# A fused attention and expert kernel on one core: one order of attention groups for all engines, 32-query local blocks, and both masks as bias products on TensorE

## The chip, the cores and the metric

The kernel runs on one core of one Trainium2 chip. The metric is the device time of one launch in microseconds (us), the median of three runs. The profile shows one execution on the same core.

## The reference, cut to what matters

Four sequences of 512 tokens with 128 features go through two attention layers with residuals, a layer norm, a mixture of eight experts (two per token) and a second layer norm. This is the part that the change touches (B, S = 4, 512; H, KVH, HD = 16, 4, 8; WIN = 32):

```python
def sdpa(q, k, v, mask):
    scores = jnp.einsum('bhqd,bhkd->bhqk', q, k) / np.sqrt(HD)
    scores = jnp.where(mask, scores, -1e+30)
    probs = jax.nn.softmax(scores, axis=-1)
    return jnp.einsum('bhqk,bhkd->bhqd', probs, v)

# layer 0, global: K and V from a latent of 32, 4 heads of K and V for 16 of Q
q, k = qk_norm(rope(q, 1e6)), qk_norm(rope(k, 1e6)); mask = i[:, None] >= i[None, :]
# layer 1, local: the same heads, base 1e4
diff = i[:, None] - i[None, :]; mask = (diff >= 0) & (diff < WIN)

x = x + global_latent_attn(rmsnorm(x, norm1_w), ...)
x = x + local_gqa_attn(rmsnorm(x, norm2_w), ...)
x = layernorm(hidden + x); x = layernorm(x + experts(x))
```

## The kernel before, in words

**Engines and order.** The program is written out by hand for each engine (PE is TensorE, ACT ScalarE, DVE VectorE, POOL GpSimd, SP the engine that issues most DMAs). Each engine runs its instructions in order, and semaphores tie them. The four sequences ("batches") are numbered by a pass `it` (0, 1) and a half `u` (0, 1), and each half has its own buffers.

**A batch's way.** `first_layer`: project the tokens (L577), copy the projection out (ACT), rotate, normalise and split into f16 pieces (DVE), turn queries and keys (L592, L602) and copy them out (ACT L922, DVE). Then global attention. `second_layer`: turn the outputs (L701), normalise (DVE), turn (L709), project (L717), add the residual, turn (L563), and the same preparation for local attention. Then local attention, `finish` (L701, L709, L717, residual, layer norm) and `route` (turn L725, router L733, choice on DVE, ranks L743, scatter of the rows by POOL, L514). After the last batch come 39 tiles of expert work (L835 to L853) and the final norm.

**Global attention.** Scores stand with keys on 128 rows of output. A group holds 1024 columns of `ps_s`, two heads of keys with 512 columns each; `parts1(k)` gives its parts, and a causal part only has the queries from its key tile on. Each product has 32 rows of contraction (one head's four f16 terms of 8), so two heads lie on different rows of TensorE (L621). ACT takes the exponential of a group (L958) into one of six `probs` buffers. POOL sets the triangle of the diagonal tile to zero (`masks`, L504). Two groups make a "quad", for which the value products (L641, 128 rows by 32 columns, f32) run when POOL is done. Of five quads, two have one part of 512 columns per head, two have parts of 128 and 384, one has two of 256.

**Local attention.** Eight groups per batch, each of 64 queries of all 16 heads against 128 keys. For each of four key heads a product of a window bias of 256 columns with the identity (L625) opens the sum, and a product of 256 columns over all 128 rows (L627), with keys padded by zeros in `kT2`, closes it. Values: L657.

**What sets the order.** `attend(it, l, u, beside)` goes through one batch of one layer, and the tables `BESIDE_01` and so on say at which half-quad a step of another batch runs beside it. Each engine follows the same tables. The order is global 0, global 1, local 0, local 1, global 2, global 3, local 2, local 3. PE waits at `score` for the exponential two groups back, at a value product for POOL (global) or ACT (local).

Of the kernel before, what the change touches and what calls it, by code (L numbers as in the profile page):

```python
# [39 lines left out]
P = 128  # L40
D = 128
# [19 lines left out]
PAD = 64  # L61
BLK = 64
MB = S // BLK
# [8 lines left out]
GROUPS = (20, MB)  # L72
QUADS = GROUPS[0] // 2
UNITS = (QUADS, MB)
# [13 lines left out]
def window_bias():  # L88

    key = np.arange(P)[:, None] - BLK  # L90
    diff = np.arange(BLK)[None, :] - key
    block = np.where((diff >= 0) & (diff < WIN), 0.0, MASKED).astype(np.float16)
    return np.ascontiguousarray(np.broadcast_to(block[:, None, :], (P, REP, BLK)).reshape(P, REP * BLK))
# [85 lines left out]
def block_program(nc: bass.Bass, x_tok, x_feat, w_qkv1, w_kv_down_t, w_kv_up, w_qkv2, wo, norm_w,  # L179
# [4 lines left out]
    with ExitStack() as ctx:  # L184
# [10 lines left out]


# [4 lines left out]
        window_sb = sb("window_sb", [P, REP * BLK], F16)  # L201
# [17 lines left out]
        x_in = [sb(f"x_in{u}", [P, QT, D]) for u in range(HALVES)]  # L219
        xT = [[sb(f"xT{l}_{u}", [P, S]) for u in range(HALVES)] for l in range(2)]  # L220
# [13 lines left out]
        rot = sb("rot", [P, QT, NH, HD])  # L234
        qk16 = [sb(f"qk16_{u}", [P, QT, NH, TERMS, HD], F16) for u in range(HALVES)]
        qT = [sb(f"qT{u}", [P, REP, S], F16) for u in range(HALVES)]
        kT1 = [sb(f"kT1_{u}", [P, S], F16) for u in range(HALVES)]
        kT2 = [sb(f"kT2_{u}", [P, KVH, PAD + S], F16) for u in range(HALVES)]
        v1 = [sb(f"v1_{u}", [P, QT, KVH, 2, HW]) for u in range(HALVES)]
        v2 = [sb(f"v2_{u}", [P, MB, KVH, HW]) for u in range(HALVES)]  # L240
        PN = 6
        probs = [sb(f"probs{n}", [P, 1024]) for n in range(PN)]
        o_sb = [[sb(f"o_sb{l}_{n}", [P, S]) for n in range((2, QT)[l])] for l in range(2)]
        rden = sb("rden", [P, QT * H])
        on = sb("on", [P, QT, D])
        oT = sb("oT", [P, S])
# [23 lines left out]
        x_loaded = [Event(sem(f"x_loaded{u}"), 32) for u in range(HALVES)]  # L270
        qkv_ready = events("qkv_ready", 2, 2)
        raw_ready = events("raw_ready", 2, 2)
        sq_ready = events("sq_ready", 2, 2)
        arg_ready = events("arg_ready", 1, 1, start=1)
        ln_ready = events("ln_ready", 1, 1)
        guess_ready = events("guess_ready", 1, 1)
        inv_ready = events("inv_ready", 1, 1)
        v_ready = events("v_ready", 1, 1, start=1)
        split_ready = events("split_ready", 1, 1, start=1)
        turned = events("turned", 3, 3)  # L280
        qT_a = events("qT_a", 1, 1)
        qT_b = events("qT_b", 1, 1)
        kT_ready = events("kT_ready", 1, 1)
        scores = Event(sem("scores"), 2 * sum(GROUPS))
        exped = Event(sem("exped"), 2 * sum(GROUPS), start=1)
        masked = [Event(sem(f"masked{u}"), GROUPS[0]) for u in range(HALVES)]
        pv = Event(sem("pv"), 2 * sum(UNITS), start=1)

        o_out = [[Event(sem(f"o_out{l}_{u}"), (2, QT)[l], start=l) for u in range(HALVES)] for l in range(2)]

        o_turned = [[Event(sem(f"o_turned{l}_{u}"), (2, QT)[l], start=l) for u in range(HALVES)] for l in range(2)]
        on_part = events("on_part", 2, 4)
# [27 lines left out]


        first = {(0, 0): 0, (0, 1): GROUPS[0], (1, 0): 2 * GROUPS[0], (1, 1): 2 * GROUPS[0] + GROUPS[1]}
        first_unit = {(0, 0): 0, (0, 1): UNITS[0], (1, 0): 2 * UNITS[0], (1, 1): 2 * UNITS[0] + UNITS[1]}
        LAG = 3
        LAG_QUADS = 2
# [54 lines left out]
        def diagonals(g, k):  # L380

            step, width = ((512, P), (512, 2 * P), (256, P))[(0, 1, 0, 1, 2)[k % 5]]
            tri = probs[g % PN][:, :].rearrange("p (h n) -> p h n", n=step)[:, :, 0:width]
            return tri, [[0, 1024 // step], [0, width // P], [1, P]]
# [1137 lines left out]
```

## Time and profile before

| | us |
|---|---|
| median of 3 runs (lowest, highest) | 435.74 (434.38, 438.86) |
| the profiled execution's own time | 435.25 |
| its span, first to last instruction | 433.5 |
| PE busy in the span | 309.5 |
| ACT busy | 197.4 |
| DVE busy | 220.6 |
| POOL busy | 133.0 |
| granted TensorE clock, mean (1.0 is 2.4 GHz) | 0.877 |

Busy times are shares of the whole span, over stages with different limits. A matmul's end is modelled, so PE's work is better read from the distance between starts. "128*32 128x256 f32" is a product with 128 rows of contraction and 32 columns of output, 256 columns wide, in f32.

### The profile page before, as it was taken

What the parts mean: (1) busy time and instruction counts of PE and PEld (TensorE: products, weight loads), DVE (VectorE), ACT (ScalarE), POOL (GpSimd) and SP (SyncE); (2) the same over time, 40 slices, a digit from 0 to 9 for tenths busy, and PEclk for the clock granted to TensorE, in tenths of its full rate; (3) what the DMA queues carried; (4) which work ended last, traced back from release to release, by engine and by line L of the source; (5) the groups of instructions that cost most, each with busy time, mean ns of one, the idle gap of its engine ahead of it and who ended that gap; (6) DMA issues with size and microseconds to landing.
All of it is one profiled execution on the core that took longest, in us unless ns stands there. A gap on an engine that the chain in (4) does not pass through costs nothing. (4 is left out here: it accounts for less than half of the span.)

```text
span 433.5 us, 8836 instructions
## 1 busy us (share of the span) xinstructions
PE 309.5 (71%) x2759; PEld 222.2 (51%) x2760; DVE 220.6 (51%) x673; ACT 197.4 (46%) x303; POOL 133.0 (31%) x178
## 2 busy tenths in 40 slices
PE   3269887787785886887787873009999999999400
PEld 2132442554553243442545642008999999999300
DVE  3744338565654655668565465812444444444265
ACT  3089798464654962478463730102332333332103
POOL 9035336000001631237760033420333333333220
PEclk9988999998996888589998995556999999999855
DMA  6999710010000000000110000062778777776153
GB/s 193 271 318 274 172 50 0 2 50 0 2 2 1 2 0 2 1 2 2 56 45 2 1 20 31 28 233 67 236 236 239 228 237 234 238 237 184 29 191 97
DMA packets 39597, 45.63 MB, mean 105 GB/s; under 512 B 3472, under 2 KB 32704, under 8 KB 39440
## 3 DMA queue, kind: packets, MB, share of 16 engines
q1 hardware_dynamic: 36640, 37.88, 31.4%
q0 software_dynamic: 2640, 7.25, 4.7%
q8 instruction: 17, 0.28, 0.3%
q10 hardware_dynamic: 288, 0.11, 0.1%
q14 instruction: 12, 0.10, 0.1%
HBM read 30.21 MB, written 15.03 MB: 104 GB/s over the span
## 5 line engine op out<-in xcount | busy, mean ns | idle before, releaser
L958 ACT ACTIVATE probs<-ps_s 128x1024 f32<-128x1024 f32 x112 | 109.6, 1025 | 39.0 <-PE ps_s L627 20.1
L504 POOL TENSOR_SCALAR_AFFINE_SELECT probs<-probs 128x512 f32<-128x512 f32 (+1 forms) x80 | 50.9, 640 | 135.7 <-ACT probs L958 135.2
L844 PE MATMUL ps_s<-by_sin,staged 128*128 128x128 f32 x624 | 78.3, 281 | 0.0
L844 PEld LDWEIGHTS ps_s<-by_sin,staged 128*128 128x128 f32 x624 | 75.2, 197 | 0.0
L536 POOL DMA_INDIRECT expert_rows<-probs,idu x39 | 37.3, 957 | 86.1 <-DVE idu L1402 71.5
L1398 DVE TENSOR_TENSOR probs<-probs,ps_s 128x512 f32<-128x512 f32 x39 | 26.8, 687 | 53.8 <-PE ps_s L844 48.7
L1044 ACT ACTIVATE probs<-ps_s 128x512 f32<-128x512 f32 x39 | 23.3, 597 | 60.5 <-PE ps_s L844 60.5
L641 PE MATMUL ps_o<-probs,v 128*32 128x256 f32 (+3 forms) x512 | 47.9, 486 | 0.9 <-POOL probs L504 0.9
L514 POOL DMA_INDIRECT routed_rows<-x,slot x32 | 31.6, 987 | 49.2 <-issue 49.2
L853 PE MATMUL ps_w<-mlp_down_sb,probs 128*128 x312 | 41.3, 275 | 0.7 <-DVE probs L1408 0.7
L621 PE MATMUL ps_s<-qT,kT 32*128 32x384 f16 (+3 forms) x256 | 31.8, 342 | 11.0 <-ACT probs L958 9.3
L853 PEld LDWEIGHTS ps_w<-mlp_down_sb,probs 128*128 128x128 f32 x312 | 37.9, 192 | 0.9 <-issue 0.9
L625 PE MATMUL ps_s<-window_sb,half_sb 128*128 128x256 f16 x128 | 29.8, 274 | 11.1 <-ACT probs L958 5.9
L621 PEld LDWEIGHTS ps_s<-qT,kT 32*128 32x128 f16 x256 | 8.1, 95 | 46.4 <-ACT probs L958 36.6
L627 PE MATMUL ps_s<-qT,kT 128*128 128x256 f16 x128 | 29.6, 273 | 0.0
L1050 ACT COPY by_sin<-ps_w 128x128 f32<-128x128 f32 x39 | 10.3, 265 | 35.4 <-PE ps_w L860 19.8
L625 PEld LDWEIGHTS ps_s<-window_sb,half_sb 128*128 128x128 f16 x128 | 12.5, 97 | 20.6 <-issue 11.9
L1408 DVE TENSOR_SCALAR probs<-ps_w,mean_w 128x128 f32<-128x128 f32 x39 | 13.7, 351 | 14.5 <-PE ps_w L853 14.5
L657 PE MATMUL ps_o<-probs,v 128*32 128x256 f32 x256 | 21.0, 417 | 0.0
L592 PE MATMUL ps_w<-half_sb,qk 128*128 128x128 f16 x128 | 10.8, 252 | 13.3 <-issue 13.3
L701 PE MATMUL ps_w<-eye_sb,o_sb 128*128 128x128 f32 x96 | 14.6, 302 | 7.7 <-DVE on L1199 5.4
L641 PEld LDWEIGHTS ps_o<-probs,v 128*32 128x32 f32 x512 | 12.7, 114 | 12.6 <-issue 8.1
(190 smaller groups left out, 412.9 us busy)
## 6 DMA issues: line engine op xcount, KB each, us to landing
staged<-in_experts SPq DMA_DIRECT2D x39, 512.0 KB
routed_rows<-pad_rows SPq DMA_DIRECT2D x8, 1122.0 KB, 13.2
by_cos<-routed_rows SPq DMA_DIRECT2D x39, 66.0 KB, 2.3
mlp_down_sb<-in_down_t POOLq DMA_DIRECT2D x1, 2048.0 KB, 13.0
v<-expert_rows SPq DMA_DIRECT2D x4, 512.0 KB, 5.6
x_in<-in_x_tok SPq DMA_DIRECT2D x4, 256.0 KB, 2.9
xT<-in_x_feat SPq DMA_DIRECT2D x4, 256.0 KB, 3.5
expert_rows<-probs,idu POOLq DMA_INDIRECT x39
```

The source lines that it names most:

```text
L504: nc.gpsimd.affine_select(out=tri, in_=tri, compare_op=ALU.is_ge, fill=0.0, base=0, pattern=pattern, channel_multiplier=-1).then_inc(maske ...
L514: nc.gpsimd.indirect_dma_start(rows, bass.IndirectOffsetOnAxis(ap=slot[u][:, k, t:t + 1], axis=0), x1[it * HALVES + u][:, t, :], None).the ...
L536: nc.gpsimd.indirect_dma_start(parts, bass.IndirectOffsetOnAxis(ap=idu[n][:, 0:1], axis=0), ys[n], None).then_inc(placed[n], 16)
L621: last = nc.tensor.matmul(ps_s[:, g % 2, 512 * h + off:512 * h + off + width], kT1[u][rows_j, P * kt:P * kt + P], qT[u][rows_j, c, P * kt: ...
L625: nc.tensor.matmul(ps_s[:, g % 2, 256 * j:256 * j + 256], eye16, window_sb[:, 0:REP * BLK], start=True, stop=False)
L627: last = nc.tensor.matmul(ps_s[:, g % 2, 256 * j:256 * j + 256], kT2[u][:, j, BLK * n:BLK * n + P], qT[u][:, :, BLK * n:BLK * n + BLK], st ...
L641: last = nc.tensor.matmul(ps_o[32 * j:32 * j + HW, bank, P * kt:S], v1[u][:, kt, j, c % 2, :], probs[(g + j // 2) % PN][:, col:col + width ...
L844: last = nc.tensor.matmul(ps_s[:, turn % 2, col:col + P], staged[turn][:, col:col + P], xsT[turn % 2], start=True, stop=True)
L853: last = nc.tensor.matmul(ps_w[:, 1, 0:D], hid[n][:, P * f:P * f + P], mlp_down_sb[:, bass.ds(e * (FC * D) + f * D, D)], start=(f == 0), s ...
L958: nc.scalar.activation(probs[g % PN][:, :], ps_s[:, g % 2, :], ACT.Exp, scale=SCALE).then_inc(exped.sem, 1)
L1044: nc.scalar.activation(sg[n], ps_s[:, n, 0:F], ACT.Silu).then_inc(silu_ready, 1)
L1398: nc.vector.tensor_tensor(hid[n], sg[n], ps_s[:, n, F:2 * F], ALU.mult).then_inc(hid_ready, 1)
```

## The change

- One list, `TIMELINE`, orders quads of both layers for all engines: global 0, global 1, local 0, global 2, local 1, global 3, local 2, then five empty places, local 3, seven empty places. Value products follow two places behind (`LAG`). The tables `FIRST`, `SECOND`, `FINISH`, `ROUTE` place the steps at half-places 0 to 119.
- The triangle of a causal part becomes a product of a 128*128 bias with the identity, added to the scores in `ps_s`. POOL's `masks` go. Value products wait for ACT in place of POOL.
- A local quad holds 8 blocks of 32 queries for all 16 heads, each against 64 keys, two blocks side by side in the rows of one tile. A head gets a bias product of 512 columns, and then eight products of 128 columns, 32 rows by 64 columns of TensorE. There are 16 local groups in place of 32, so 96 exponentials in place of 112.
- `kT2` padded with zeros per head becomes one `kT` per layer and half; `qT`, `kT`, `rot`, `on` and `oT` get a buffer per layer, and `x_in` and the layer 0 `xT` one per batch, all loaded at the start.

```diff
-GROUPS = (20, MB)
-QUADS = GROUPS[0] // 2
-UNITS = (QUADS, MB)
+QUADS = (10, 2)
+LAG = 2
+TIMELINE = ([(0, 0, k) for k in range(10)] + [(0, 1, k) for k in range(10)] + [(1, 0, k) for k in range(2)]
+            + [(0, 2, k) for k in range(10)] + [(1, 1, k) for k in range(2)]
+            + [(0, 3, k) for k in range(10)] + [(1, 2, k) for k in range(2)] + [None] * 5
+            + [(1, 3, k) for k in range(2)] + [None] * 7)
+ORDER = [quad for quad in TIMELINE if quad is not None]
...
-            def masks(it, u):
-
-                for n in range(GROUPS[0]):
-                    g = first[0, u] + n
...
-                    nc.gpsimd.affine_select(out=tri, in_=tri, compare_op=ALU.is_ge, fill=0.0, base=0,
-                                            pattern=pattern, channel_multiplier=-1).then_inc(masked[u].sem, 1)
...
+            def score(n):
+                l, b, k = ORDER[n // 2]
...
+                pe.wait_ge(exped.sem, exped.at(0, max(n - 1, 0)))
+                for h in range(2):
+                    j = 2 * (n % 2) + h
+                    rows_j = slice(HW * j, HW * j + HW)
                     if l == 0:
-                        for kt, c, off, width in parts1(n // 2):
-                            for h in range(2):
...
-                                last = nc.tensor.matmul(ps_s[:, g % 2, 512 * h + off:512 * h + off + width],
-                                                        kT1[u][rows_j, P * kt:P * kt + P], qT[u][rows_j, c, P * kt:S], start=True, stop=True)
+                        for kt, c, off, width in parts1(k):
+                            nc.tensor.matmul(ps_s[:, n % 2, 512 * h + off:512 * h + off + width],
+                                             kT[0][u][rows_j, PAD + P * kt:PAD + P * kt + P], qT[0][u][rows_j, c, P * kt:S], start=True, stop=False, skip_group_check=True)
+                            last = nc.tensor.matmul(ps_s[:, n % 2, 512 * h + off:512 * h + off + P], eye16, window_sb[:, P:2 * P],
+                                                    start=False, stop=True, skip_group_check=True)
                     else:
-                        for j in range(KVH):
-                            nc.tensor.matmul(ps_s[:, g % 2, 256 * j:256 * j + 256], eye16, window_sb[:, 0:REP * BLK],
-                                             start=True, stop=False)
...
+                        each_query = eye16[:, 0:PAD].unsqueeze(1).broadcast_to((P, 512 // PAD, PAD))
+                        nc.tensor.matmul(ps_s[:, n % 2, 512 * h:512 * h + 512], window_sb[:, 0:P], each_query,
+                                         start=True, stop=False, skip_group_check=True)
+                        for half_no in range(2):
+                            keys = slice(HALF * half_no, HALF * half_no + HALF)
+                            for piece in range(4):
...
+                                last = nc.tensor.matmul(ps_s[keys, n % 2, col:col + P], kT[1][u][rows_j, at:at + HALF],
+                                                        qT[1][u][rows_j, :, at:at + PAD], start=False, stop=(piece == 3),
+                                                        skip_group_check=True)
+                last.then_inc(scores, 1)
...
+            for i, quad in enumerate(TIMELINE):
+                if quad is not None:
+                    score(2 * quads_to[quad] - 2)
+                for work in beside:
+                    work(2 * i)
+                if quad is not None:
+                    score(2 * quads_to[quad] - 1)
+                if i >= LAG and TIMELINE[i - LAG] is not None:
+                    value(quads_to[TIMELINE[i - LAG]] - 1)
+                for work in beside:
+                    work(2 * i + 1)
...
+FIRST = {1: (0, 5, 12, 14), 2: (20, 24, 28, 29), 3: (44, 48, 53, 54)}
+SECOND = {0: (15, 24, 26, 28, 29, 31, 34, 38, 39), 1: (35, 48, 50, 53, 54, 56, 59, 62, 63),
+          2: (59, 72, 74, 76, 77, 79, 82, 86, 87), 3: (83, 92, 93, 94, 95, 96, 98, 100, 101)}
```

**PE, global attention of batch 0, third to fifth quad.** Before: key scores (L621) of two heads stand behind each other, then values (L641):

```order
L621 MATMUL ps_s<-qT,kT_0 128x256 x8
L641 MATMUL ps_o<-probs,v_0 32x512 x4
L621 MATMUL ps_s<-qT,kT_0 128x512 x4
L641 MATMUL ps_o<-probs,v_0 32x128 x4
L641 MATMUL ps_o<-probs,v_0 32x384 x4
L621 MATMUL ps_s<-qT,kT_0 128x128 x2
L621 MATMUL ps_s<-qT,kT_0 128x384 x2
```

After, a quad earlier (L594 is a key score, L596 the bias, L629 the values):

```order
L594 MATMUL ps_s<-qT_0,kT_0 128x512
L596 MATMUL ps_s<-window_sb,half_sb 128x128
L629 MATMUL ps_o<-probs,v_0 32x512 x4
L594 MATMUL ps_s<-qT_0,kT_0 128x128
L596 MATMUL ps_s<-window_sb,half_sb 128x128
L594 MATMUL ps_s<-qT_0,kT_0 128x384
```

A bias product now stands between any two key scores.

**PE, the entry into local attention of batch 0.** Before: the turns of queries and keys (L592, L602), values of a global quad, then a window product (L625) and a key product (L627), four such pairs in a group:

```order
L592 MATMUL ps_w<-half_sb,qk_0 128x128 x16
L641 MATMUL ps_o<-probs,v_1 32x128 x4
L641 MATMUL ps_o<-probs,v_1 32x384 x4
L602 MATMUL ps_w<-half_sb,qk_0 128x128 x4
L641 MATMUL ps_o<-probs,v_1 32x256 x8
L625 MATMUL ps_s<-window_sb,half_sb 128x256
L627 MATMUL ps_s<-qT,kT_0 128x256
```

After (L578 turns the keys, L600 is the window product, L608 the key products, and the last two rows repeat for each head):

```order
L594 MATMUL ps_s<-qT_1,kT_1 128x256
L596 MATMUL ps_s<-window_sb,half_sb 128x128
L629 MATMUL ps_o<-probs,v_1 32x512 x4
L578 MATMUL ps_w<-half_sb,qk_0 128x128 x4
L600 MATMUL ps_s<-half_sb,window_sb 128x512
L608 MATMUL ps_s<-qT_0,kT_0 64x128 x8
```

Each head now has one window product and eight products of half the array's columns, of another shape, and the last two quads of global batch 1 take their values among the local scores.

**ACT, a preparation for local attention.** Before, from the copy of the projection (L908) to the copy of the turned queries (L922) for `u` = 0 of the second pass:

```order
L908 COPY raw<-ps_w 128x384 x2
L910 ACTIVATE sq<-raw 128x640
L958 ACTIVATE probs<-ps_s 128x1024 x6
L915 ACTIVATE inv<-ms 128x84
L917 ACTIVATE inv<-inv 128x84
L958 ACTIVATE probs<-ps_s 128x1024 x5
L922 COPY qT<-ps_w 128x4x256
```

After, the same steps for batch 0 (L863 the projection, L895 the exponentials, L877 the queries):

```order
L863 COPY raw<-ps_w 128x384 x2
L865 ACTIVATE sq<-raw 128x640
L895 ACTIVATE probs<-ps_s 128x1024 x3
L870 ACTIVATE inv<-ms 128x84
L872 ACTIVATE inv<-inv 128x84
L895 ACTIVATE probs<-ps_s 128x1024 x4
L877 COPY qT_0<-ps_w 128x4x256
```

Seven exponentials stand between the two copies, where eleven stood.

## Rows read from the trace of the kernel before

**Rows 1.** Busy times by stretch: us, then PE, PEld, DVE, ACT, POOL busy, clock, DMA

```profile
22.00:80.00 58.00, 46.96 (x467) 19.30 (x468) 29.27 (x60) 46.23 (x57) 24.91 (x40) 0.94 0.60 151
...
127.60:208.00 80.40, 61.45 (x530) 29.72 (x526) 48.63 (x160) 49.65 (x66) 28.86 (x43) 0.81 0.01 3
...
234.00:255.50 21.50, 18.59 (x181) 12.54 (x179) 10.02 (x53) 11.12 (x16) 0.16 (x1) 1.00 0.01 2
```

**Rows 2.** The page's costliest groups: busy, mean ns, idle before and its releaser

```profile
L958 ACT ACTIVATE probs<-ps_s 128x1024 f32<-128x1024 f32 x112 | 109.6, 1025 | 39.0 <-PE ps_s L627 20.1
L504 POOL TENSOR_SCALAR_AFFINE_SELECT probs<-probs 128x512 f32<-128x512 f32 (+1 forms) x80 | 50.9, 640 | 135.7 <-ACT probs L958 135.2
...
L641 PE MATMUL ps_o<-probs,v 128*32 128x256 f32 (+3 forms) x512 | 47.9, 486 | 0.9 <-POOL probs L504 0.9
```

**Rows 3.** Timeline of PE in global attention, batch 0: start, length in us

```profile
39.39 0.39 PE L621 MATMUL ps_s<-qT,kT 32*128 32x128 f16 x4 [0.26 <-ACT probs L958]
39.71 1.07 PE L641 MATMUL ps_o<-probs,v 128*32 128x256 f32 x16
40.71 0.90 PE L621 MATMUL ps_s<-qT,kT 32*128 32x512 f16 x4
...
45.87 0.40 PE L602 MATMUL ps_w<-half_sb,qk 128*128 128x128 f16 x4
46.19 0.39 PE L621 MATMUL ps_s<-qT,kT 32*128 32x256 f16 x4
```

**Rows 4.** Timeline of PE in local attention of batch 2

```profile
219.47 0.28 PE L625 MATMUL ps_s<-window_sb,half_sb 128*128 128x256 f16 x1
219.59 0.27 PE L627 MATMUL ps_s<-qT,kT 128*128 128x256 f16 x1
219.70 0.27 PE L625 MATMUL ps_s<-window_sb,half_sb 128*128 128x256 f16 x1
...
221.02 0.28 PE L625 MATMUL ps_s<-window_sb,half_sb 128*128 128x256 f16 x1
```

**Rows 5.** Timeline of PE, the steps of batch 0 beside global attention

```profile
51.27 1.09 PE L701 MATMUL ps_w<-eye_sb,o_sb 128*128 128x128 f32 x8 [0.55 <-DVE o_sb L1181]
...
53.75 0.66 PE L709 MATMUL ps_w<-eye_sb,on 128*128 128x128 f32 x4 [0.62 <-DVE on L1188]
...
56.44 1.16 PE L717 MATMUL ps_w<-wo_sb,oT 128*128 128x128 f32 x8
...
60.69 1.57 PE L577 MATMUL ps_w<-wqkv,xT 128*128 128x192 f32 x8
```

**Rows 6.** Busy times by stretch, where the clock falls (columns of rows 1)

```profile
30.00:35.00 5.00, 5.00 (x38) 1.13 (x40) 3.64 (x10) 4.10 (x6) 2.38 (x4) 0.50 1.23 276
...
127.50:132.00 4.50, 1.58 (x17) 0.95 (x10) 3.59 (x21) 1.83 (x5) 0.42 (x1) 1.00 0.00 0
132.00:137.50 5.50, 4.79 (x17) 4.02 (x18) 1.21 (x6) 2.02 (x3) 0.42 (x1) 0.50 0.00 0
```

**Rows 7.** Timeline of PE at a granted clock of 0.5

```profile
160.44 0.60 PE L621 MATMUL ps_s<-qT,kT 32*128 32x256 f16 x4
160.98 1.11 PE L709 MATMUL ps_w<-eye_sb,on 128*128 128x128 f32 x4
162.03 0.61 PE L621 MATMUL ps_s<-qT,kT 32*128 32x256 f16 x4
162.56 1.94 PE L641 MATMUL ps_o<-probs,v 128*32 128x512 f32 x8
164.43 1.86 PE L717 MATMUL ps_w<-wo_sb,oT 128*128 128x128 f32 x7
```

**Rows 8.** Timeline of PE at the corners of attention

```profile
22.41 0.61 PE L621 MATMUL ps_s<-qT,kT 32*128 32x512 f16 x2 [0.72 <-ACT qT L922]
...
206.80 1.07 PE L641 MATMUL ps_o<-probs,v 128*32 128x256 f32 x16
...
233.90 0.27 PE L625 MATMUL ps_s<-window_sb,half_sb 128*128 128x256 f16 x1 [1.50 <-DVE kT L1171]
...
254.83 0.64 PE L657 MATMUL ps_o<-probs,v 128*32 128x256 f32 x8
```

More of the change, by code:

```diff
@@ L694, in turn_outputs @@
+                last.then_inc(pv.sem, 1)
+                if ends:
+                    o[bank].lend(o_out[l][u], it, (k // 5 if l == 0 else k) + 1)
+                    uses[0] += 1
+            def turn_outputs(it, l, u):
+                for n in range(2):
                     pe.wait_ge(o_out[l][u].sem, o_out[l][u].at(it, (2, n + 1)[l]))
-                    w[n % 2].wait_free(pe)
+                    w[n].wait_free(pe)
                     for k in range(4):
@@ L978, in _, with first_layer @@
             act.sem_inc(exped.sem, 1)
[L979 to L982 removed]
+            def first_layer(b, steps):
+                it, u = divmod(b, HALVES)
                 def work(n):
@@ L1226, in residual2, with first_result @@
                 tell(dve, nc.vector.scalar_tensor_tensor(out=var, in0=gap, scalar=0.25, in1=var, op0=ALU.mult, op1=ALU.add), zarg_ready[u], it, 1)
+            def first_result(chain, it, u):
+                mean, gap, var, root = (ln_s[:, n, :] for n in range(4))
                 dve.wait_ge(zguess_ready[u].sem, zguess_ready[u].at(it, 1))
@@ new lines, in finish, with work, route @@
+            def finish(b, steps):
+                it, u = divmod(b, HALVES)
+                def work(n):
+                    if n == steps[2]:
+                        normalise(chain, it, 1, u)
+                    if n == steps[4]:
+                        residual2(chain, it, u)
+                    if n == steps[5]:
+                        first_result(chain, it, u)
+                return work
+            def route(b, steps):
+                it, u = divmod(b, HALVES)
+                def work(n):
+                    if n == steps[0]:
+                        take_logits(chain, it, u)
+                        choose(chain, it, u)
+                    if n == steps[1]:
+                        take_ranks(chain, it, u)
+                        place(chain, it, u)
+                        add_weights(chain, it, u)
+                return work
@@ L1349, in _ @@
+            beside = ([second_layer(b, SECOND[b]) for b in range(B)] + [first_layer(b, FIRST[b]) for b in range(1, B)]
+                      + [finish(b, FINISH[b]) for b in range(B)] + [route(b, ROUTE[b]) for b in range(B)])
+            for n in range(len(ALONE)):
+                first_layer(0, ALONE)(n)
+            for n in range(2 * len(TIMELINE)):
+                for work in beside:
+                    work(n)
             after_loop = chain.base + chain.n
```

607 lines of the change are left out of this document (243 added, 364 removed).

## The prediction

> **What bounds the kernel now.** First read the stretches of the span [rows 1]. Attention with the work beside it runs from 22.4 us, where the first score product starts, to 255.5 us, where the last local value product ends [rows 8]. Routing, experts and the end, the other 180 us, are not touched: what the change is worth is how far that 255.5 moves. In attention no engine is full. PE is busy 47.0 of 58.0 us in the first two global batches and 61.5 of 80.4 us in the next two [rows 1]. Then the page's groups [rows 2]: 112 exponentials of 1.03 us on ACT, 80 triangular masks of 0.64 us on POOL, and the value products wait only 0.9 us for POOL in all, so the masks are hidden already. A group of four global heads ("quad", two exponentials) has a pace of 2.05 us on ACT.
>
> What PE itself needs is read from starts, because the busy figure holds modelled ends [rows 3]. Four score products of 128, 128, 384 and 384 columns start at 39.39 (a row shows its first form), the value products behind them at 39.71. At a granted clock of 1.0 (2.4 GHz), 256 f16 columns take 0.107 us: full-array products of 256 columns start 0.11 us apart [rows 4]. Serially those 1024 columns would need 0.43 us; they took 0.32, so two heads on different 32 rows run side by side (0.213 us), and 0.107 us is left for the change of shape from 32*128 to 128*32. The same remainder stands between 128*128 and 32*128: four products of 128 columns from 45.87 (0.213 us), the next shape at 46.19, again 0.107 us over. Where the shape stays, as between window and key products, nothing is lost [rows 4]. So each change of shape costs 0.107 us. The values of a quad take 1.00 us from 39.71 to 40.71, their own change out included.
>
> PE today, per quad: two times 0.213, a change, 1.00, together 1.53 us, for 40 quads 61 us. Global attention is thus paced by ACT and waits, and PE has slack.
>
> **The change, part by part.** *Causal bias.* The masks of POOL go (80 times 0.64 us, worth at most the 0.9 us of waits). In their place, behind each part of each head's scores stands a 128*128 product of 128 columns. It costs 0.053 us of columns, but it makes two changes of shape and it parts the two heads that ran side by side. A 512-column head costs 0.213 + 0.053 + 2 x 0.107 = 0.48 us. Of five quads two have four such heads: 1.92 + 1.00 = 2.92 us. The other three have eight parts of 256 columns on average: 8 x (0.107 + 0.053 + 0.214) = 2.99, with values 3.99 us. The mean is 3.56 us, for 40 quads 142.5 us against 61. That is above ACT's 2.05, so PE sets the pace, and all of the slack goes first.
>
> *Local blocks.* Now a group of 64 queries costs 1.55 us (219.47 to 221.02, [rows 4]), 32 of them 49.6 us. After: per head a window product of 512 columns (0.213), eight of 128 columns on 32*64 at 0.056 each (0.053 for the columns, and the 3 ns by which the products of 256 in [rows 4] exceed 0.107; 0.45), two changes: 0.88; four heads 3.5, values 1.0 (half of the columns of two groups in twice the products): 4.5 us for a quad, eight of them 36 us. 32*64 is not in this trace. If its two halves ran side by side a quad would cost 3.6 us; if weight loads of 0.1 us stood open before each product, 7.5 us. I take 4.5, since the loads between products of one shape are hidden in [rows 3, 4]. Sixteen exponentials fewer (16.4 us of ACT) pay only where ACT is late, which it no longer is.
>
> *Order.* Up to the last value of the last global batch (207.9 us now, [rows 8]) PE has: 40 quads 142.5, two local batches 4 x 4.5 = 18, and the steps beside [rows 5, 3]: a first preparation 2.8 us (projection 1.50, queries 16 x 0.056 + change, keys 0.32), a second 6.1 (output turns 1.02, turn 0.6, projection 1.1, turn 0.6, and the 2.8 of before), a finish 2.7, a route 2.0. Three, three, two and one of them are 34.1 us. So 22.4 + 142.5 + 18 + 34.1 = 217.0 us without any wait, against 207.9: +9.1 us. By the same prices PE needed 144 us of the 207.9 before: 64 us were slack, and the change adds 73.
>
> *Waits and clock.* The steps stand at fixed places, and PE waits in order. Between the projection of a batch and its query turn DVE and ACT work in series; in ACT's order 11 exponentials stand there now, at 1.03 us each or more, and 7 after, at the 1.8 us of half a quad on PE. So the steps meet their data about as now or slightly earlier. I put 10 us for such waits: seven query turns of about 1.5 us. The bounds are 0 and 25, well under the 64 us that waits and ACT's pace take now. The granted clock falls to 0.5 (1.2 GHz) after thin stretches: PE was busy 1.58 of 4.50 us ahead of 132, and then ran 5.5 us at 0.50 [rows 6]. At that level [rows 7] four 256-column products in pairs (0.43) and a change take 0.54 us, four f32 turns of 0.213 and the change back 1.05: the two changes are 0.31 us together. Values take 1.87. A quad is then (2 x (4 x 0.844 + 1.87) + 3 x (1.71 + 8 x 0.417 + 1.87)) / 5 = 6.2 us, 2.7 us more than at full clock. Four such quads: +11 us. The bounds are none, and all of one stage pair (20 quads, +54).
>
> *Tail.* From the last global value to the first local score of the last batch 26.0 us pass (207.9 to 233.9), a chain over DVE, ACT and PE that stays. Local attention of that batch took 21.5 us, to 255.5 [rows 1, 8]. After: four score halves of 1.75, an exponential 1.03, values 1.0, a route 2.0, a wait 1: 12 us, so -9.5 (only -4 at half clock).
>
> *Loads.* Two more batches of tokens are loaded ahead of the fill of the routed rows; PE's first score does not wait for them. I take 0, up to +4. SP has no other work there. POOL's shorter queue changes nothing: scatters are issued behind slots that come at the same place of the tail.
>
> Sum against the profiled execution: 435.25 + 9.1 + 10 + 11 - 9.5 = 456 us. The median before is 435.74, the same within what a measurement tells (about 1%).
>
> **A rule against the rows.** The rows show 0.107 us at each change of shape. The Trainium skill, TensorE: Matmul & The Clock Gate, section Back-to-back issue gap, gives an isolated matmul N / 2.4 + 2.5 ns. By that formula a quad's scores would be 1.1 to 1.3 us in place of 1.9 to 3.0, and the sum about 406. By the rows' changes it is 456. The Trainium skill, TensorEngine Tiling (Array Packing), section Key Properties, says that a change of the tiling mode, unlike a change of the tile within it, drains the engine; by that rule the forecast stands, and this trace agrees with 0.107 us where the shape changes between bursts. No row of before shows a single product between two changes.
>
> **Rivals.** (1) *The clock stays low.* Once at 0.50, alternating shapes leave much of PE's time empty, and the stretches that brought the clock back (132 to 137.5, PE 4.79 of 5.50 busy) were dense. A global quad is not, so the fall may last for some 20 quads instead of 4: 456 + 16 x 2.7 = 499 us. For: the falls at 30 and 132 both stand in global stages. Against: PE will wait less often. (2) *The alternation is cheap*, faster than before. A change of shape might cost less when a burst is a single product that writes the same bank, or the 0.107 might be a wait at a group's edge. Then 512 changes in global scores and 32 in local ones ahead of 217 us lose 0.107 each, -58 us; ACT's pace and its waits (2.05 against a PE quad of 2.2) give some back, about 8: 406 us. It decides from 0.067 us a change: below that the kernel is faster. Against: every pair of shapes in the rows pays it, whoever was waited for. (3) *It evens out*: PE never waits for a step and the clock never falls, so the 10 and the 11 us are absent: 435 us. For: PE has more queued work in every stage. Against: PE was busy only 81 and 76% of the global stages of [rows 1], with steps that wait in order, and those steps stay.
>
> **Numbers.** The bound by changes of shape, with short falls: 0.56, at 456, own range 440 to 478. Low clock for long: 0.24, 480 to 520. Cheap alternation: 0.13, 395 to 428. Even: 0.07, 430 to 440. The range takes 430 to 505, which leaves out most of the cheap case and the end of the low-clock one. Faster by over 1%: 0.15; within: 0.06; slower: 0.79.
>
> **What would show it.** In the profile after, a score row and its bias row alternate, and from one score to the next of the same head stand 0.37 us for 256 columns; 0.16 us would be rival 2. A quad takes 3.5 us or more and ACT's exponentials wait for PE at most of the 96. The clock column shows long 0.50 in global stages for rival 1. The last global value ends near 238 us, the last batch's local scores start 26 us later, and the last local value ends 12 us after that. The forecast is wrong if the drain differs in alternation, if 32*64 products open their loads, or if the steps' waits are far from 10 us.

## The result, and the profile after

The changed kernel takes 536.25 us (median of 4 runs, 529.34 to 538.21), the kernel before 435.06 (4 runs beside it): 1.236 times as long, 95% interval 1.227 to 1.245. The forecast was 456 us, with a range that ended at 505. The profiled execution has a span of 534.4 us (before 433.5) and a mean granted clock of 0.701 (before 0.877). Some executions of a kernel run slower as a whole, and the ratios and their intervals leave these out, which is why some experiments below come with a median and the spread of their runs alone.

The stretches that answer to [rows 1], and local attention of the last batch (us, busy PE, PEld, DVE, ACT, POOL, clock, DMA):

```profile
22.00:80.00 58.00, 57.65 (x257) 20.92 (x258) 10.18 (x24) 24.10 (x28) 0.00 (x0) 0.53 0.66 162
127.60:208.00 80.40, 76.88 (x497) 35.97 (x496) 29.41 (x70) 35.22 (x45) 0.00 (x0) 0.66 0.00 1
340.00:358.00 18.00, 15.84 (x155) 9.91 (x155) 6.68 (x38) 5.74 (x10) 1.26 (x2) 0.50 0.01 3
```

From 22 to 80 us PE is "busy" for 57.65 of 58 us, yet issues 257 products where it issued 467, at a mean clock of 0.53 instead of 0.94. The costliest ACT group, from the page, answers to [rows 2]:

```profile
L895 ACT ACTIVATE probs<-ps_s 128x1024 f32<-128x1024 f32 x96 | 98.2, 1024 | 157.8 <-PE ps_s L596 120.7
```

The exponentials cost as much each as before (1024 ns), but ACT now sits idle 157.8 us ahead of them, 120.7 of it for the bias product L596. PE sets the pace of the global stages, as forecast. Its timeline answers to [rows 3] where the granted clock is 1.0 (start, length):

```profile
120.71 0.33 PE L594 MATMUL ps_s<-qT,kT 32*128 32x384 f16 x1
120.97 0.23 PE L596 MATMUL ps_s<-window_sb,half_sb 128*128 128x128 f16 x1
121.14 0.22 PE L594 MATMUL ps_s<-qT,kT 32*128 32x128 f16 x1
121.29 0.23 PE L596 MATMUL ps_s<-window_sb,half_sb 128*128 128x128 f16 x1
121.45 0.33 PE L594 MATMUL ps_s<-qT,kT 32*128 32x384 f16 x1
...
131.26 0.28 PE L594 MATMUL ps_s<-qT,kT 32*128 32x256 f16 x1
131.47 0.23 PE L596 MATMUL ps_s<-window_sb,half_sb 128*128 128x128 f16 x1
131.64 0.28 PE L594 MATMUL ps_s<-qT,kT 32*128 32x256 f16 x1
```

From start to start a 256-column score and its bias take 0.38 us (131.26 to 131.64; 0.37 was forecast): 0.16 of columns and two changes of shape at 0.11. Where the clock is at 0.50 the same alternation, and local attention of the last batch with its corners ([rows 4, 8] before), read:

```profile
49.53 0.60 PE L594 MATMUL ps_s<-qT,kT 32*128 32x512 f16 x1
50.07 0.29 PE L596 MATMUL ps_s<-window_sb,half_sb 128*128 128x128 f16 x1
50.29 0.60 PE L594 MATMUL ps_s<-qT,kT 32*128 32x512 f16 x1
...
308.72 1.51 PE L629 MATMUL ps_o<-probs,v 128*32 128x256 f32 x12
...
340.28 0.58 PE L600 MATMUL ps_s<-half_sb,window_sb 128*128 128x512 f16 x1 [0.72 <-DVE kT L1110]
340.79 0.64 PE L608 MATMUL ps_s<-qT,kT 32*64 32x128 f16 x8
341.37 0.61 PE L600 MATMUL ps_s<-half_sb,window_sb 128*128 128x512 f16 x1
...
354.22 3.64 PE L637 MATMUL ps_o<-probs,v 128*32 128x128 f32 x64
```

A 512-column head takes 0.76 us there: 0.53 of columns, and 0.23 left for two changes. A change of shape thus costs about 0.11 us at either clock, where the columns double. How a whole quad scales is read from PE, from the start of one quad's first score to the start of the next one's; first two quads at the high level, then two at the low one:

```profile
124.37 0.38 PE L594 MATMUL ps_s<-qT,kT 32*128 32x512 f16 x1
...
127.28 0.22 PE L594 MATMUL ps_s<-qT,kT 32*128 32x128 f16 x1
...
48.03 0.60 PE L594 MATMUL ps_s<-qT,kT 32*128 32x512 f16 x1
...
52.91 0.28 PE L594 MATMUL ps_s<-qT,kT 32*128 32x128 f16 x1
...
66.11 0.28 PE L594 MATMUL ps_s<-qT,kT 32*128 32x128 f16 x1
...
72.29 0.39 PE L594 MATMUL ps_s<-qT,kT 32*128 32x256 f16 x1
```

A quad with one part per head takes 2.91 us at the high level (124.37 to 127.28) and 4.88 at the low one (48.03 to 52.91). A quad with two parts per head, the dearer kind and three of every five, takes 3.98 (127.28 to 131.26) and 6.18 (66.11 to 72.29). The means over five quads are 3.55 and 5.66 us. ACT's exponentials now follow PE, two to a quad:

```profile
44.10 1.02 ACT L895 ACTIVATE probs<-ps_s 128x1024 f32<-128x1024 f32 x1 [3.00 <-PE ps_s L596]
...
49.64 1.02 ACT L895 ACTIVATE probs<-ps_s 128x1024 f32<-128x1024 f32 x1 [2.35 <-PE ps_s L596]
...
55.17 1.02 ACT L895 ACTIVATE probs<-ps_s 128x1024 f32<-128x1024 f32 x1 [3.00 <-PE ps_s L596]
...
121.98 1.02 ACT L895 ACTIVATE probs<-ps_s 128x1024 f32<-128x1024 f32 x1 [0.24 <-PE ps_s L596]
...
125.43 1.02 ACT L895 ACTIVATE probs<-ps_s 128x1024 f32<-128x1024 f32 x1 [0.94 <-PE ps_s L596]
```

From one of these rows to the next stand 5.53 us at the low level and 3.45 at the high one. Each such distance runs from the middle of a quad to the middle of a quad of the other kind, so it is the mean of two kinds, and below it serves as a sign of the level. The low level is not an episode:

```profile
22.40:310.20 287.80, 278.82 (x1682) 125.46 (x1682) 94.00 (x275) 122.99 (x154) 9.26 (x10) 0.63 0.14 35
30.20:112.10 81.90, 81.90 (x381) 31.59 (x380) 19.71 (x47) 31.48 (x38) 0.00 (x0) 0.50 0.36 80
```

Between 22.4 and 310.2 us it holds for 213 us by the clock's records (a mean of 0.63), 81.9 of them in one piece from 30.2, where the kernel before had 44 in all of attention.

### The profile page after: what moved, and what is told of

It reads as the page before. It is cut to its first block, busy times and chain, and to the rows that moved or that the text cites. A ratio compares the mean times of both kernels' runs of the same rounds, so it can differ in the third digit from the quotient of the medians.

```text
span 534.4 us, 9114 instructions
## 1 busy us (share of the span) xinstructions
PE 436.5 (82%) x3015; PEld 269.8 (50%) x3016; DVE 205.7 (38%) x649; ACT 182.7 (34%) x279; POOL 79.8 (15%) x102
## 4 chain that ended last, share of the span: by engine, by line
PE 77%; DVE 7%; issue 6%; DMA 3%; ACT 2%; POOL 2%; SPq 1%; ACTq 0%; DVEq 0%; POOLq 0%
PE ps_s L594 15%; PE ps_s L799 13%; PE ps_o L629 12%; PE ps_s L596 9%; PE ps_w L808 7%; PE ps_w L553 3%; PE ps_s L608 3%; PE ps_s L600 3%; PE ps_o L637 2%; POOL routed_rows L497 2%; PE ps_w L674 2%; PE ps_w L655 2%; PE ps_w L568 2%; PE ps_w L666 1%; DMA v<-expert_rows 1%
## 5 line engine op out<-in xcount | busy, mean ns | idle before, releaser
L895 ACT ACTIVATE probs<-ps_s 128x1024 f32<-128x1024 f32 x96 | 98.2, 1024 | 157.8 <-PE ps_s L596 120.7
L594 PE MATMUL ps_s<-qT,kT 32*128 32x128 f16 (+3 forms) x256 | 100.3, 392 | 0.7 <-ACT qT L877 0.7
L596 PE MATMUL ps_s<-window_sb,half_sb 128*128 128x128 f16 x256 | 68.2, 266 | 0.0
L629 PE MATMUL ps_o<-probs,v 128*32 128x256 f32 (+3 forms) x512 | 67.4, 654 | 0.0
L596 PEld LDWEIGHTS ps_s<-window_sb,half_sb 128*128 128x128 f16 x256 | 26.2, 102 | 58.7 <-issue 50.1
L594 PEld LDWEIGHTS ps_s<-qT,kT 32*128 32x128 f16 x256 | 24.4, 95 | 57.8 <-ACT probs L895 25.4
L1054 DVE TENSOR_TENSOR by_cos<-raw,rope_sb 128x640 f32<-128x640 f32 x8 | 6.6, 826 | 64.2 <-ACT raw L863 64.2
L553 PE MATMUL ps_w<-wqkv,xT 128*128 128x192 f32 x64 | 19.1, 465 | 2.8 <-DMA xT<-in_x_feat 2.0
L600 PE MATMUL ps_s<-half_sb,window_sb 128*128 128x512 f16 x32 | 17.9, 559 | 2.9 <-DVE kT L1110 2.9
L629 PEld LDWEIGHTS ps_o<-probs,v 128*32 128x32 f32 x512 | 15.8, 141 | 7.8 <-issue 3.8
L608 PE MATMUL ps_s<-qT,kT 32*64 32x128 f16 x256 | 19.5, 295 | 0.0
```

The source lines that it names most:

```text
L553: last = nc.tensor.matmul(ps_w[:, n, 256 * t:256 * t + QKV], (xT[0][HALVES * it + u], xT[1][u])[l][:, P * tile:P * tile + P], wqkv[:, l, : ...
L594: nc.tensor.matmul(ps_s[:, n % 2, 512 * h + off:512 * h + off + width], kT[0][u][rows_j, PAD + P * kt:PAD + P * kt + P], qT[0][u][rows_j, ...
L596: last = nc.tensor.matmul(ps_s[:, n % 2, 512 * h + off:512 * h + off + P], eye16, window_sb[:, P:2 * P], start=False, stop=True, skip_grou ...
L600: nc.tensor.matmul(ps_s[:, n % 2, 512 * h:512 * h + 512], window_sb[:, 0:P], each_query, start=True, stop=False, skip_group_check=True)
L608: last = nc.tensor.matmul(ps_s[keys, n % 2, col:col + P], kT[1][u][rows_j, at:at + HALF], qT[1][u][rows_j, :, at:at + PAD], start=False, s ...
L629: last = nc.tensor.matmul(ps_o[32 * j:32 * j + HW, bank, P * kt:S], v1[u][:, kt, j, c % 2, :], probs[(2 * q + j // 2) % PN][:, col:col + w ...
```

## Experiments

All start from the changed kernel, unless it is said otherwise. "Low" is the time at a granted clock of 0.5 inside attention, by the clock's records of one profile of each kernel. In experiments 1 (first and third form) and 2 these records begin at about 35 us, with PE still at the low pace a little before, so their figures are some us too small.

**1. Alternation taken away in three ways.** Grouped, which leaves 160 of the 512 changes of shape in the global scores:

```diff
-for h: for each part: score(h); bias(h)
+for each part: score(h0); score(h1)
+for each part: bias(h0); bias(h1)
```

> The changed kernel with one edit: in a global group the key scores of both heads come first, side by side on their rows, and then all bias products of the group. Same products, same sums, two changes of shape per group in place of 4 or 8. Theory A (changes of shape empty TensorE and thereby also hold the clock at 0.5): a quad costs 2.1 to 2.3 us at full clock, the clock stands mostly at 1.0 in attention, 400 to 430 us. Theory B (the clock stays low because products of 32 rows use a quarter of the array, whatever the changes): quads of 4 us at 0.5, 455 to 480 us. Theory C (the new order and its tables are to blame): above 500 us.

Where a bank holds two parts, the bias of the first is not added but written over its scores: this kernel leaves part of the computation out, its products are the same. Measured: 443.69 us, ratio 1.027 (1.018 to 1.037), low 82 us.

```diff
-kT[0][u][rows_j, PAD + P * kt:...], qT[0][u][rows_j, c, P * kt:S]
+kT[0][u][:, PAD + P * kt:...], qT[0][u][:, c, P * kt:S]
```

> The changed kernel with one edit: each global key score is taken over all 128 rows in place of its head's 32, so that score and bias have one shape; the scores then hold the sum over the four key heads (computation changed there, output not the reference's). Same number, order and columns of products. A and B: no change of shape in a group and a full array, 0.16 us from score to score of 256 columns, clock at 1.0, 400 to 430 us. C: above 500 us. If it stays near 536 us, the alternation itself is not the cost.

Measured: 443.51 us (437.34 to 445.67), low 79 us.

```diff
-eye16, window_sb[:, P:2 * P]
+eye16[rows_j, :], window_sb[rows_j, P:2 * P]
```

> The changed kernel with one edit: each global bias product is taken over the 32 rows of its head alone, so that score and bias have the shape 32*128; only 32 of 128 keys of a diagonal tile get their bias (computation left out there). Same number, order and columns of products as the changed kernel and as the variant over all rows. A: no changes of shape in a group, so 400 to 430 us with the clock at 1.0, as over all rows. B: the changes are gone but the clock stays at 0.5 through the global stages, quads of about 4.2 us, 460 to 490 us. This one tells A from B.

Measured: 446.44 us, ratio 1.030 (1.020 to 1.040), low 130 us.

Taking the changes of shape away (all 512 in the last two forms, 352 in the first) gives 90 to 93 us, whichever side is made equal, with all 256 bias products still there. So the loss is the change of shape, not the added products, and not the 32 rows of the array that scores use: the form in 32 rows throughout runs longest at the low clock, but loses only 3 us by it. All three sit 13 us or more above the expected 400 to 430: something else costs a little.

**2. Masks on GpSimd again, all else as changed.**

```diff
-            nc.tensor.matmul(ps_s[...], eye16, window_sb[:, P:2 * P], start=False, stop=True)
+    (PE)    pe.wait_ge(masked, ...)
+    (POOL)  affine_select(out=tri, in_=tri, ...).then_inc(masked, 1)
```

> The changed kernel with the causal bias products taken out and POOL's triangle masks put back (the value products of global attention wait for POOL again, heads side by side as before); order, tables and local blocks stay as changed. A and B: quads paced by ACT at 2.05 us, 400 to 440 us, the clock mostly 1.0 as in the kernel before. C: above 500 us, since order and tables stay.

Measured: 447.99 us, ratio 1.035 (1.025 to 1.045), low 120 us. PE's longest waits in its attention:

```profile
PE ps_s L609 <- ACT probs L914: 10.3, 12, 2.3
PE ps_w L685 <- DVE on L1151: 8.6, 2, 5.6
PE ps_o L656 <- DVE o_sb L1134: 7.6, 2, 4.0
PE ps_w L584 <- issue: 5.4, 2, 4.3
PE ps_o L648 <- POOL probs L513: 4.6, 1, 4.6
```

(us in total, times, longest.) The first is ACT's pace in the global scores; the others are steps at places where their data is not there yet. Without any causal bias product the new order is 3.5% slower than before. The waits are one candidate for it (PE was idle 59.9 us in attention, 48.5 before), the longer low time (120 against 44) is another, and neither was tested apart: experiment 8 moves some of these steps and gains nothing.

**3. Alternation alone, in the kernel before.** Its order, 64-query blocks and loads stay; each part's score is followed by its bias, and the masks go.

```diff
+                                nc.tensor.matmul(ps_s[...], kT1[u][rows_j, ...], qT[u][rows_j, ...], start=True, stop=False)
+                                nc.tensor.matmul(ps_s[...], eye16, causal, start=False, stop=True)
-                    nc.gpsimd.affine_select(out=tri, in_=tri, ...)
```

> The kernel before, in its own order and with its own 64-query local blocks and loads, with one part of the change alone: after each part of a head's key scores the causal bias product over all 128 rows, and no mask on GpSimd. Theory A (the alternation is the whole of the loss but some 10 us): 512 changes at 0.107 us are 55 us and the clock stays low in most of attention, 510 to 535 us, with over 180 us at the low level. Rival C2 (the alternation costs that much only together with the new order of groups, because the order of before has pauses in which the clock recovers): 455 to 490 us, with under 130 us at the low level.

Measured: 547.83 us, ratio 1.265 (1.256 to 1.274), above both expectations. It records 154 us of low time, but the clock's records begin at 73.7 us in this trace, so before that the level is read from the exponentials:

```profile
51.19 1.02 ACT L958 ACTIVATE probs<-ps_s 128x1024 f32<-128x1024 f32 x1 [2.35 <-PE ps_s L621]
...
56.72 1.02 ACT L958 ACTIVATE probs<-ps_s 128x1024 f32<-128x1024 f32 x1 [3.00 <-PE ps_s L621]
...
62.26 1.02 ACT L958 ACTIVATE probs<-ps_s 128x1024 f32<-128x1024 f32 x1 [2.35 <-PE ps_s L621]
```

5.53 us to the quad: the low level, in the old order as in the new. The alternation alone is the whole of the loss. The rest of the change, taken with it, gives 12 us back (547.8 to 536.3), though with masks on GpSimd it costs some 15 (experiment 2); why its sign turns was not looked into.

**4. More work between two changes.** Each bias product is issued twice.

```diff
+                            for twice in range(2):
+                                last = nc.tensor.matmul(ps_s[...], eye16, window_sb[:, P:2 * P], start=False, stop=(twice == 1))
```

> The kernel after with each causal bias product issued twice in a row (the mask is twice as deep, the result the same): the same 512 changes of shape and 256 more full-row products of 128 columns, 0.054 us each at the high clock and 0.107 us at the low, so 14 to 27 us of work more and no wait more. Theory A1 (the emptying at each change keeps the clock low, and a little more work between two changes does not matter): the clock stays low in most of attention, and the time rises by 20 to 27 us, to 555 to 565. Rival A2 (the clock follows how densely TensorE is fed, and the second product fills part of the holes): low stretches fall well under 250 us, and the time rises by less than 10 us or falls.

Measured: 531.26 us, but its four runs spread from 518.79 to 563.94. The clock's records begin at 124.0 us here; the exponentials before it:

```profile
54.87 1.02 ACT L896 ACTIVATE probs<-ps_s 128x1024 f32<-128x1024 f32 x1 [2.56 <-PE ps_s L597]
...
61.04 1.02 ACT L896 ACTIVATE probs<-ps_s 128x1024 f32<-128x1024 f32 x1 [3.43 <-PE ps_s L597]
...
134.20 1.02 ACT L896 ACTIVATE probs<-ps_s 128x1024 f32<-128x1024 f32 x1 [0.46 <-PE ps_s L597]
...
137.99 1.02 ACT L896 ACTIVATE probs<-ps_s 128x1024 f32<-128x1024 f32 x1 [1.05 <-PE ps_s L597]
```

The distance rose by what the products cost (six of them stand in it), 3.45 to 3.79 us at the high level and 5.53 to 6.17 at the low one, so the holes were not filled. Low time is about 190 us (98 recorded, some 91 before 122 by the 6.17 pace) against 254. That offsets the added work, as the rival said; but with such a spread one profile does not settle it.

**5. The bias first.** One bias product per head starts the bank, over both diagonal blocks where there are two; the scores of both heads then add to it or fill what is left. 160 changes of shape instead of 512, and nothing is left out. The Trainium skill, PSUM — Partial Sum Buffer, section The four PSUM rules, says why: a starting product clears the marks of the entire bank, and a later one adds only where a mark is set. By that rule the grouped form of experiment 1 writes the first part's bias over its scores where a bank holds two, and this one keeps all.

```diff
+                    for h in range(2):
+                        nc.tensor.matmul(out, eye16, causal.broadcast_to((P, count, P)), start=True, stop=False)
+                    for kt, c, off, width in parts1(k):
+                        for h in range(2):
+                            nc.tensor.matmul(ps_s[...], kT[0][u][rows_j, ...], qT[0][u][rows_j, ...], start=False, stop=True)
```

> The kernel after with the causal bias written first: per half-quad one bias product for each of its two heads (it starts the bank, and covers both diagonal blocks where a bank has two), then all key scores of both heads add onto it or fill what is left. Two changes of shape per half-quad are left (160 in all instead of 512), and 160 bias products instead of 256. Theory A (the changes themselves, 0.107 us each at either clock, plus a clock that stays low while they go on at that density): 352 changes fewer are 38 us, and the clock does as in the grouped form, with 60 to 100 us at the low level in attention; in all 437 to 448 us. If what pulls the clock down is the presence of full-row bias products beside 32-row scores, whatever their number: 470 us or more with over 150 us at the low level.

Measured: 436.49 us, ratio 1.007 (0.998 to 1.015), low 68 us recorded from 39.2 us on, and some 10 us more before it: the values that start at 31.68 and 35.71 take the 1.94 us of the low level.

```profile
127.60:208.00 80.40, 69.04 (x665) 36.26 (x659) 44.41 (x154) 43.43 (x58) 7.75 (x8) 0.81 0.03 8
```

665 products in the stretch where the changed kernel issued 497, at a clock of 0.81 instead of 0.66, as before.

**6. Between the two.** Both scores of a part, then both biases of the part: 256 changes, all 512 products.

```diff
-for h: for each part: score(h); bias(h)
+for each part: score(h0); score(h1); bias(h0); bias(h1)
```

> The kernel after with both heads' score products of a part issued first and then both bias products of that part: 256 changes of shape instead of 512, the same 512 products. The changes alone are worth 256 x 0.107 = 27 us at either clock against after, and 96 of them are 10 us against the form with the bias first (160 changes, 436 us). Theory E (the low clock comes in proportion to how often the array is emptied): low stretches between the 70 us of the bias-first form and the 254 us of after, some 120 us, and a time of 460 to 485 us. Rival F (it is a step: below some density of changes the clock behaves as without any): 70 to 90 us at the low level and 443 to 452 us.

Measured: 451.93 us, ratio 1.040 (1.031 to 1.050), low 109 us. The time is the rival's (443 to 452), the low stretches are nearer to the first theory's. From 256 changes to 512, 27 us of changes bring 84 us; from 160 to 256, 10 us of changes and 96 more bias products bring 15. Over these three forms the clock's share grows faster than the number of changes. The number alone does not set it: the forms with no change in the global scores had 79 and 130 us low (experiment 1), and the one without causal bias 120 (experiment 2).

**7. The bias first in the kernel before.** Same edit on the order of before, masks gone.

```diff
-                    pe.wait_ge(masked[u].sem, masked[u].at(it, 2 * k + 2))
+                    pe.wait_ge(exped.sem, exped.at(it, g + 2))
```

> The kernel before, in its own order, with one part of the change alone in the form with the bias first: per half-quad two bias products over all 128 rows, then the scores of both heads, and no mask on GpSimd (160 changes). By the changes and products alone it costs 160 x (0.107 + about 0.07) = 28 us of TensorE at most, part of which lies where TensorE now waits; the values no longer wait for GpSimd. Theory A (order, 32-query blocks and loads of the change are worth nothing against those of before once the changes are few): within 10 us of the bias-first form in the new order, 436 to 447 us. Rival G (the old order has pauses that take up the extra products, and the new order is what costs): under 431 us.

Measured: 439.04 us, ratio 1.010 (0.999 to 1.021), as theory A had it. The new order with the same bias form (436.49) is no worse.

**8. Steps and local blocks.** First, on the form of experiment 5, the second copy of global values earlier on VectorE and three steps of TensorE later:

```diff
+                    if n == 2 * TIMELINE.index((0, b, 9)) + 5:
+                        copy_global(it, u, 1)
-FINISH = {0: (46, 48, 58, 60, 61, 64)   SECOND 2: (59, 72, 74, 76, 77, 79, 82, ...
+FINISH = {0: (46, 48, 58, 62, 63, 66)   SECOND 2: (59, 72, 74, 76, 78, 80, 83, ...
```

> The form with the bias first, and in it the second copy of global values moved up on VectorE to the place right behind the last value product that it needs, and three steps of TensorE set later by one or two half-quads (turning of normalised outputs of batch 0, second transposition and projection of batch 2). Theory D (what is left over the kernel before is waits of TensorE at steps that come too early for half-quads of 1.03 us, 3.0 and 3.2 us at local values, 1.6 us and 2.3 us at two transpositions, and the low clock that follows each): the waits at these four places go, 10 us in all, the low clock shrinks by 20 us or more, and the time is 8 to 18 us under the form with the bias first, 423 to 436 us. Rival (the waits only move to the next step, or the clock falls all the same): within 3 us of the form with the bias first.

Measured: 439.37 us (431.14 to 448.89), ratio 1.002 (0.989 to 1.015): nothing gained beyond the spread. Then that copy alone:

> The form with the bias first and the earlier copy of global values alone, without the grouped window products of the local blocks: it tells which of the two parts gave the 16 us between the bias-first form (436 us) and the last form (421 us). By the times between exponentials of the last form, a local quad went from 3.69 us to 2.83 us (the grouped windows, 8 quads, 7 us), and the wait at the first local values (6.73 us to 2.47 us in batch 0) went with the early copy. Theory H (waits that are removed also keep the clock up, so the copy gives more than its own 4 us): 424 to 430 us. Rival W (the grouped windows give nearly all): 433 to 438 us. If it comes out at 421 us or less, the windows gave nothing.

Measured: 433.23 us (6 runs, 425.88 to 437.97), ratio 0.987 (0.980 to 0.995). The median lies in the rival's range, but three runs are at 426 to 430 and three at 437 to 438, so the copy's gain is between nothing and some 7 us. And the copy together with grouped windows in local blocks:

```diff
-for h: window(h); eight key products(h)
+window(h0); window(h1); eight key products(h0); eight key products(h1)
```

> The form with the bias first, with the same done to the local blocks (the window products of both heads, then both heads' key products: 32 changes of shape fewer, 3.4 us) and the second copy of global values moved up on VectorE to right behind its last value product, which takes away TensorE's waits of about 3 us at the first local value of batches 0 and 1. Theory: 3 us of changes and some 5 us of waits go, and the time is 425 to 434 us, under the kernel before (433 us). Rival (the clock gives back nothing, and the waits move on): 434 to 440 us, as the bias-first form.

Measured: 420.85 us (4 runs, 414.76 to 427.93), against 434.47 us (7 runs, 430.14 to 436.68) of the kernel before: the medians stand as 0.969, and the two spreads do not meet. Its stretch, and its first local quad of batch 1:

```profile
127.60:208.00 80.40, 67.44 (x750) 36.80 (x746) 46.12 (x163) 44.31 (x61) 15.61 (x16) 0.87 0.05 15
```

```profile
137.85 0.60 PE L602 MATMUL ps_s<-half_sb,window_sb 128*128 128x512 f16 x2
138.39 0.45 PE L614 MATMUL ps_s<-qT,kT 32*64 32x128 f16 x16
138.76 1.07 PE L635 MATMUL ps_o<-probs,v 128*32 128x128 f32 x16
139.76 0.60 PE L602 MATMUL ps_s<-half_sb,window_sb 128*128 128x512 f16 x2
```

Two heads take 0.91 us (137.85 to 138.76), where in experiment 5 they take 1.33 (145.24 to 146.57):

```profile
145.24 0.39 PE L605 MATMUL ps_s<-half_sb,window_sb 128*128 128x512 f16 x1
145.55 0.42 PE L613 MATMUL ps_s<-qT,kT 32*64 32x128 f16 x8
145.91 0.39 PE L605 MATMUL ps_s<-half_sb,window_sb 128*128 128x512 f16 x1
146.23 0.42 PE L613 MATMUL ps_s<-qT,kT 32*64 32x128 f16 x8
146.57 0.75 PE L634 MATMUL ps_o<-probs,v 128*32 128x128 f32 x12
```

Two changes of shape fewer (0.21), and sixteen key products of two heads and two halves, now next to each other, take 0.37 us where eight of one head take 0.36. Over the 16 pairs of heads that is 16 x 0.42 = 7 us of the 12 between the medians of the copy alone and of both. The last 5 or so go with less time at the low clock. Counted from 39.2 us on in all three, it is 68 us in experiment 5, 67 with the copy alone and 48 with both, so it fell with the grouped windows; what it gave was not separated further.

## Why the prediction was wrong

The direction and what bounds the stage (PE, by its changes of shape) were right, the size was not. By its own steps:

*Cost of a change of shape, and of the quad.* Right: 0.38 us for a pair where 0.37 was forecast, quads of 2.91 and 3.98 at the high clock against 2.92 and 3.99, a mean of 3.55 against 3.56. The Trainium skill, TensorEngine Tiling (Array Packing), section Key Properties, has the engine drained at every change of mode; the pair above and experiments 1 and 6 now bear that out for single products. By the formula of the Trainium skill, TensorE: Matmul & The Clock Gate, section Back-to-back issue gap, a 128-column bias would take 56 ns, an estimate, where the rows have 0.16 to 0.17 with its change of shape (120.97 to 121.14). The rival of a cheap alternation fell.

*Local blocks.* The lower bound of 3.6 held instead of the 4.5 taken: the two halves of 32*64 run side by side, so eight products take 0.36 us with a change of shape, 0.25 without, where 0.45 was put for the products alone.

*Waits of steps.* The sum was right, and that is in part luck: PE was idle 9.0 us between 22.4 and 310.2 (278.8 of 287.8 us busy), forecast 10. The 10 stood for seven query turns, but those waited 1.0 us at most; local values and scores, key turns and the router waited nearly all of it. The slow quads may have given the steps time: in experiment 5, with cheaper quads, PE is idle 39 us in attention.

*Low clock.* This step failed. The forecast put four quads of 40 at the low level, at 2.7 us each, +11 us, and named the case of 20 quads as rival 1. Measured: 213 of the 288 us before the last global value. A quad there costs 2.1 us more than at the high level (5.66 against 3.55), so of each low microsecond 0.37 is lost: 213 x 0.37 = 79 us, an estimate that takes the other work to scale as a quad does. The 2.7 was itself too high, since it put two changes at 0.31 us at the low level where the rows after have 0.23. In the forecast's sum, 217.0 + 10 + 79 = 306 for the last global value; it came at 310.2, not at 238. The Trainium skill, TensorE: Matmul & The Clock Gate, section Terms, puts the penalty at the low time times one less the ratio, by that page an estimate of 106 us here; the rows have less, since a change of shape takes as long at either level. The reason given against rival 1, that PE would wait less often, was true (23.0 us idle in attention, 48.5 before) and beside the point: the clock was at 0.50 in one piece from 30.2 to 112.1 us, and PE was busy 57.65 of the 58 us from 22 to 80. A busy figure near 100% covers the time lost at changes of shape. Rival 1 had the right mechanism, but with 20 quads its 499 us was short too.

*Tail.* The -9.5 us came out at 0: from the last global value to the last local one 47.6 us pass, as before. The local part took 17.6 us (340.3 to 357.9), just what the forecast had put "at half clock" and not taken; the chain ahead of it took 30.1 instead of 26.0, at the low clock for most of it.

*Loads*: 0, as taken. The part after attention is 176.5 us long, 178.0 before.

The two misses have one root: a clock that was priced as a short episode was the state of the stage. For the tail this is read from its clock alone and was not tested apart. They are some 70 us and 10 us of the 80 between 456 and 536.

What stays open: why the low clock comes as it does with the number of changes (experiment 6), and whether filling the time between changes raises it (experiment 4); and why the 32-row form runs low for longer than the full-row one (130 against 79 us) at nearly the same time.

## What to carry to other kernels

Count changes of matmul shape, not only columns: an added product of another shape costs two changes, and a stage full of them can run at half clock while the profile calls the engine busy. Mask products want to be grouped, at the start of a bank, so that all products of one shape follow each other; that turned a loss of 101 us into none that the runs can tell from zero (436.49 us, ratio 1.007), and done to both kinds of attention it beat the kernel before by 3%. And when a mechanism that lengthens a stage can also lower its clock, price the stage at both levels and ask which one it would stay in, instead of adding a fixed episode.

## What the runs showed of the hardware

- A change of shape between 32*128 and 128*128 costs about 0.11 us at a granted clock of 1.0 and at 0.5 alike.
- With 512 such changes in attention the granted clock was 0.5 for 254 us, with 256 for 109, with 160 for 68 (and some 10 before its records begin), and with none in the global scores for 79 (all rows) or 130 (32 rows throughout).
- Products on 32*64 run side by side: eight of one head, 128 columns each, take 0.36 us at clock 1.0 and sixteen of two heads 0.37, each figure with one change of shape.
- The clock's records may begin late in a trace (at 73.7 and 124.0 us in two of these), and a page or a stretch then shows full clock for what came before; the pace of a repeated group tells the level. So mean clocks of two traces compare only where both records begin early.
